# Polynomial attention: when the key-value sums are mixed, and the layout they are turned into

### What is the reference?

```python
def _L1_attn_ref(x, w_in, w_out, beta):          # D_MODEL 256, N_HEADS 16, D_HEAD 16, M = 11
    q, k, v = to_heads(split(x @ w_in.T))        # B = 2, S = 1024
    q = jnp.clip(q * scale, -1.0, 1.0)
    k = jnp.clip(k * scale, -1.0, 1.0)
    tq = _cheb_features(q, M)                    # T_0 .. T_10
    tk = _cheb_features(k, M)
    tq = tq * beta[None, :, None, None, :]
    kv = jnp.einsum('bhskm,bhsv->bhkmv', tk, v)
    out = jnp.einsum('bhsdm,bhdmv->bhsv', tq, kv)
    return out.transpose(0, 2, 1, 3).reshape(B, S, D_MODEL) @ w_out.T
```

### Which lines change?

The first batch's two halves and the second batch's two halves are mixed one at a time, after the products of pieces 3, 4, 5 and 6, each followed by the clip of the next piece; before, both halves of a batch were mixed in a row after pieces 4 and 6. `turn_sums(0)` and `turn_sums(1)` are split in the same way, after pieces 3 and 4. The clips of pieces 4, 5 and 6 move from between two products of the piece before to behind its mixing. The turned sums are kept in the order column, term (`c m`) instead of term, column (`m c`): the transposes write elements 11 apart, and the multiply reads terms 2 apart instead of 64.

```diff
-    turned_kv = a.take(4 * M * 32).rearrange("p (n m c) -> p n m c", n=4, m=M)
+    turned_kv = a.take(4 * M * 32).rearrange("p (n c m) -> p n c m", n=4, m=M)
...
                 for o in range(2):
-                    nc.vector.transpose(turned_kv[:, 2 * b + o, :, :].rearrange("p m c -> p (m c)"),
-                                        mem.ps[:, SUMS + 2 * b + o, 0:M * 32]).then_inc(sums_turned, 1)
-
-            def assemble(b):
+                    nc.vector.transpose(turned_kv[:, 2 * b + o, :, :].rearrange("p c m -> p m c"),
+                                        mem.ps[:, SUMS + 2 * b + o, 0:M * 32].rearrange("p (m c) -> p m c", m=M)).then_inc(sums_turned, 1)
+
+            def assemble(b, o):
...
-                for o in range(2):
-                    for first, n, x0 in ((0, len(EVENS), 0), (1, len(ODDS), len(EVENS) ** 2)):
...
-                        own = turned_kv[:, 2 * b + o, first:M:2, :].rearrange("p x c -> p c x")
...
+                for first, n, x0 in ((0, len(EVENS), 0), (1, len(ODDS), len(EVENS) ** 2)):
...
+                    own = turned_kv[:, 2 * b + o, :, first:M:2]
...
-                if 1 <= c < 6:
+                if 1 <= c < 3:
                     clip(c + 1)
                 product(c, 9)
...
-                if c == 4:
-                    turn_sums(0)
-                    turn_sums(1)
-                    assemble(0)
-                if c == 6:
-                    assemble(1)
-                    clip(7)
+                if 3 <= c < 7:
+                    if c < 5:
+                        turn_sums(c - 3)
+                    assemble((c - 3) // 2, (c - 3) % 2)
+                    clip(c + 1)
```

More of the change, by code:

```diff
@@ L1672, in assemble @@
+            def assemble(b, o):
                 block = mem.const[:, K_BLOCK:K_BLOCK + 32]
                 dve.wait_ge(sums_turned, 2 * b + 2)
-                for o in range(2):
-                    for first, n, x0 in ((0, len(EVENS), 0), (1, len(ODDS), len(EVENS) ** 2)):
-                        t = terms[:, 0:n * 32 * n].rearrange("p (y c x) -> p y c x", y=n, c=32)
-                        g = mix[:, o, x0:x0 + n * n].rearrange("p (y x) -> p y x", y=n)
-                        own = turned_kv[:, 2 * b + o, first:M:2, :].rearrange("p x c -> p c x")
[L1679 to L1684, removed]
+                for first, n, x0 in ((0, len(EVENS), 0), (1, len(ODDS), len(EVENS) ** 2)):
+                    t = terms[:, 0:n * 32 * n].rearrange("p (y c x) -> p y c x", y=n, c=32)
+                    g = mix[:, o, x0:x0 + n * n].rearrange("p (y x) -> p y x", y=n)
+                    own = turned_kv[:, 2 * b + o, :, first:M:2]
+                    link(nc.vector.tensor_tensor(t, g[:, :, None, :].broadcast_to([P, n, 32, n]),
+                                                 own[:, None, :, :].broadcast_to([P, n, 32, n]), ALU.mult))
+                    link(nc.vector.tensor_reduce(mixed_kv[:, first:M:2, :], t, AX.X, ALU.add))
+                nc.vector.tensor_tensor(kv[:, o, b, :, :], mixed_kv, block[:, None, :].broadcast_to([P, M, 32]),
+                                        ALU.mult).then_inc(kv_ready, 1)
+                dve.wait_ge(kv_ready, 2 * b + o + 1)
```

### What does the profiler show before the change?

The page is one execution under the profiler, slowest core; times in us unless marked ns, Lnnn a source line. Parts: engine busy times, 40 slices in busy tenths (PEclk is TensorE's granted clock), DMA queues, the critical chain, the costliest instruction groups (busy, mean ns, idle before and its releaser), DMA issues. The chain is left out here.

```text
span 1359.2 us, 22189 instructions
## 1 busy us (share of the span) xinstructions
PE 1231.1 (91%) x7596; PEld 745.6 (55%) x7597; DVE 708.6 (52%) x1392; ACT 504.6 (37%) x982; POOL 248.7 (18%) x258
## 2 busy tenths in 40 slices
PE   4989999999999988999963969939999999999996
PEld 2612333323333264555532323528999999999995
DVE  6797888868888236466648587561111111111111
ACT  2516777767777844133311643411111111111110
POOL 4030000000000002156635000001222222222221
PEclk9959999989999999999986979969999999999998
DMA  4645312330300041022225000646676666666661
GB/s 123 169 143 142 57 20 31 49 49 3 48 2 2 1 168 66 17 71 82 79 75 196 1 1 1 239 142 221 223 227 229 217 211 211 215 219 230 227 213 15
DMA packets 49870, 157.64 MB, mean 116 GB/s; under 512 B 7937, under 2 KB 30017, under 8 KB 43523
## 3 DMA queue, kind: packets, MB, share of 16 engines
q1 hardware_dynamic: 37798, 134.39, 30.7%
q0 software_dynamic: 12000, 22.30, 7.6%
HBM read 133.90 MB, written 23.67 MB: 116 GB/s over the span
## 5 line engine op out<-in xcount | busy, mean ns | idle before, releaser
L564 DVE TENSOR_REDUCE NM<-banks 128x1 f32<-128x1024 f32 x256 | 300.6, 1218 | 64.0 <-PE banks L610 63.3
L544 ACT ACTIVATE arena<-banks 128x512 f32<-128x512 f32 x512 | 266.6, 602 | 102.7 <-PE banks L641 100.7
L1446 PE MATMUL banks<-arena 128*128 128x128 f32 x2496 | 286.9, 276 | 1.7 <-DMA arena<-in_gu 1.7
L1446 PEld LDWEIGHTS banks<-arena 128*128 128x128 f32 x2496 | 283.7, 193 | 1.9 <-issue 1.9
L1472 PE MATMUL banks<-arena 128*128 x780 | 182.4, 381 | 2.8 <-DVE arena L1407 1.1
L1387 DVE TENSOR_TENSOR arena<-arena,banks 128x1024 f32<-128x1024 f32 x39 | 47.6, 1221 | 255.1 <-PE banks L1446 255.1
L610 PE MATMUL banks<-arena 96*128 96x512 bf16 x512 | 172.5, 411 | 4.8 <-ACT arena L349 2.8
L641 PE MATMUL banks<-arena 99*128 99x512 bf16 x512 | 154.4, 387 | 4.2 <-issue 2.9
L1472 PEld LDWEIGHTS banks<-arena 128*128 128x128 f32 x780 | 142.1, 190 | 22.0 <-issue 5.9
L650 PE MATMUL banks<-arena 128*32 128x512 f32 x1024 | 146.5, 612 | 0.0
L1144 POOL DMA_INDIRECT arena<-rows,next_ids x70 | 68.3, 976 | 344.8 <-DVE next_ids L1366 327.9
(11 more groups left out here) (188 smaller groups left out, 1166.9 us busy)
## 6 DMA issues: line engine op xcount, KB each, us to landing
arena<-in_gu SPq DMA_DIRECT2D x39, 2048.0 KB, 7.7
arena<-qk_parts SPq DMA_DIRECT2D x96, 128.0 KB, 6.1
arena<-in_dn SPq DMA_DIRECT2D x8, 1024.0 KB, 11.4
qk_parts<-arena SPq DMA_DIRECT2D x16, 384.0 KB, 3.0
arena<-in_w SPq DMA_DIRECT2D x1, 4608.0 KB, 18.5
rows<-xw SPq DMA_DIRECT2D x2, 2176.0 KB, 8.7
arena<-parts SPq DMA_DIRECT2D x8, 512.0 KB, 7.4
arena<-in_w SPq DMA_DIRECT2D x1, 2304.0 KB, 8.9
```

The source lines that it names most:

```text
L544: nc.scalar.activation(mem.e[:, u % 4, j * N:(j + 1) * N], mem.ps[:, pair_of(unit_mod(s, qb, u)).start + j, :], ACT.Exp).then_inc(exp_done, 1)
L564: nc.vector.tensor_reduce(mem.NM[:, qb, mb:mb + 1], mem.ps[:, pair, :], AX.XY, ALU.max, negate=True).then_inc(ms_free, 1)
L1446: ins = nc.tensor.matmul(at, mem.gu[:, p, k, f * P:(f + 1) * P], xgT[:, p, k, :], start=(k == 0), stop=(k == KD - 1))
```

### What were the times without the change?

| what | value |
| --- | --- |
| median of 3 runs | 1361.27 us (1360.77 to 1361.51) |
| profiled execution, its own time | 1361.13 us |
| its span in the trace | 1359.2 us |
| TensorE busy over the span | 1231.1 us (91%) |
| VectorE busy over the span | 708.6 us (52%) |
| 780 to 815 us: TensorE busy, VectorE busy, granted TensorE clock | 23.63 us, 28.55 us, 0.80 |
| 815 to 836 us: the same | 21.00 us, 15.48 us, 1.00 |
| 836 to 860 us: the same | 21.64 us, 14.73 us, 1.00 |

### Faster or slower?

The kernel now needs 0.72% less time.

| kernel | median of the runs | ratio to the kernel before | 95% interval |
| --- | --- | --- | --- |
| before (6 runs) | 1361.02 us (1358.91 to 1362.51) | | |
| changed (6 runs) | 1350.66 us (1347.03 to 1352.6) | 0.9928 | 0.9914 to 0.9942 |

The change made the kernel 0.72% faster, 9.8 us of 1361.02 us (7.9 to 11.7 by the interval). The profiled execution of the changed kernel took 1351.84 us, with a span of 1349.9 us.

A forecast was written before the change was run, and what follows sets the result against it. The prediction took VectorE's order of work to bound the end of the polynomial attention, with TensorE idle 10.8 us. Gains of 10.8 and 2.9 us, less about 2, gave 11.5 us: 1350 us, between 1347 and 1356.

The forecast's parts named there:

- VectorE can mix the first half before TensorE's sums end, so that the first product starts right behind them, worth 10.8 us: End of polynomial attention: first half mixed near 794 us, so the first product starts at 798.0 instead of 808.85, saving 10.8 us.
- TensorE, no longer idle, runs it in 9.7 us, worth 2.9 us more: First product behind the sums in polynomial attention: 9.7 us instead of 12.57 without the idle time, about 2.9 us saved.
- The multiply falls to about 1.35 and 0.98 us with its terms two apart, a half from 6.6 to 5.2 us: VectorE's mixing multiply: 2.15 to about 1.35 us for 1152 elements, 1.54 to 0.98 for 800; a half 6.6 to 5.2.
- The transposes may lose part of their 516 ns: VectorE's transposes of the sums: writing with gaps may make them slower than today's 516 ns; no size given.
- The tenfold transpose: Strongest way to end slower: scattering transposes at about 5 us each hold back both first products, near 1365 us; slower overall 0.03.
- About 2 us are given back at the end, by the wait of the last product: Last product: half, clip, two squares and ScalarE copy stand before it; wait grows from 1.78 to about 3.5 us.
- 5.5 us if the multiply does not speed up: Whole change: gain of only 5.5 us instead of 11.5 if the mixing multiply stays as slow as before.
- Mixing in halves between the pieces lets each half nearly hide: Later pieces: VectorE's four products of 1.22 us, half and clip take about TensorE's 13.4 us a piece, so halves nearly hide.
- the sum of 11.5 us: Total gain forecast for the end of the polynomial attention: 13.7 us less about 2 given back.

### Why was the prediction right?

Forecast: 1350 us, between 1347 and 1356. Measured: 1350.66 us, against 1361.02 us before.

**Main cause.** Before the change, TensorE finished the last key-value sums at 798.0 us and then stood idle for 10.82 us, because VectorE turned and mixed the sums of the first batch only after a clip that itself waited for those last sums, and after turning the second batch's sums too. Four rows of the kernel before show it: the end of the first batch's sums on TensorE (775.47 + 4.94 = 780.4 us), the clip with its wait, the four transposes and the end of the first half's mixing.

```profile
775.47 4.94 PE L1749 MATMUL banks<-arena,xw 128*32 128x352 f32 x64
...
798.10 1.29 DVE L1649 TENSOR_SCALAR arena<-banks 128x512 f32<-128x512 f32 x2 [2.52 <-PE banks L1749]
...
800.44 1.84 DVE L1667 STREAM_TRANSPOSE arena<-banks 128x352 f32<-128x352 f32 x4
...
808.27 0.52 DVE L1682 TENSOR_TENSOR arena<-arena,const 128x352 f32<-128x352 f32 x1
```

So the first batch's sums lay complete for 20 us before VectorE turned to them. Behind that idle time TensorE's granted clock was 0.50 for 4 us and 0.76 for the next 4, so that the product took 12.57 us in place of 9.67. The change mixes the first half ahead of the waits for the last sums: VectorE is done with it 3.5 us before TensorE needs it. The first product starts 17.01 us after the first query projection (800.80 - 783.79) in place of 27.89 us (808.85 - 780.96), and takes 9.67 us. That is 10.9 + 2.9 = 13.8 us, of which 11.84 us are left at the end of the last product: the stretch from the start of the first query projection to there fell from 78.49 to 66.65 us. With the new order and the old layout the wait is gone as well; with the new layout and the old order it is still 10.31 us. So the order removes the wait. By time the change is worth 9.8 us (7.9 to 11.7).

Point by point:

- *VectorE can mix the first half before TensorE's sums end, so that the first product starts right behind them, worth 10.8 us.* Right: 10.88 us, and the new order alone does it.
- *TensorE, no longer idle, runs it in 9.7 us, worth 2.9 us more.* Right, and by the reason given: with the kernel before left as it was and TensorE merely fed with unused matmuls in its wait, the product still started 28.0 us in, took 9.67 us at a granted clock of 1.00, and the stretch was 2.82 us shorter. The size belongs to that one trace, though: with the layout alone changed the product behind a wait of 10.31 us took 11.14 us, so that the clock's share was 1.5 us there.
- *The multiply falls to about 1.35 and 0.98 us with its terms two apart, a half from 6.6 to 5.2 us.* Right: 1.363 and 1.037 us, against 2.152 and 1.540 with the old layout, and a half takes 797.32 - 791.96 = 5.36 us. One premise is misread, without harm to the size: in the old layout the multiply reads every second term of 32 columns, so its neighbours lie 64 numbers apart and not 32. The Trainium skill, "SBUF — State Buffer", section on the DMA port swizzle, says that SBUF is read at full rate only where consecutive accesses hit the same 16-byte line at least twice. The trace agrees: neighbours two fp32 numbers apart do and take 1.363 us, neighbours 64 apart do not and take 2.152 us. The Trainium skill, "VectorE: DVE Perf Modes", section on the TRN2 errata, gives (N + 151) / 0.96 ns for an fp32 `tensor_tensor` add. By that formula an estimate for 1152 elements is 1357 ns and for 800 elements 991 ns, which the trace bears out for the multiply with the new layout (1363 and 1037 ns).
- *The transposes may lose part of their 516 ns.* They lost more than that wording suggests: 802 ns, over half as much again. Two pairs in the stretch cost 1.1 us more, of which nothing is seen at TensorE in the first pair, since VectorE was early. The tenfold transpose that the forecast named as the strongest way to end slower did not come.
- *About 2 us are given back at the end, by the wait of the last product.* Right in sum, 13.78 - 11.84 = 1.94 us. The waits of the last two products are 0.81 and 2.96 us, in place of one of 1.78 us; the forecast had put 3.5 us on the last one alone. The last wait has a plain size: no projection stands between the last two products, so TensorE has only 9.67 us of work there, while the clips on which they depend are 12.63 us apart on VectorE, and 12.63 - 9.67 = 2.96.
- *5.5 us if the multiply does not speed up.* The number came out, in part by luck: with the old layout and the new order the stretch was 5.74 us shorter, 6.1 us less of a gain than with both. Of these, 4.4 us are the later start of the last product, near the 4.2 us to which four halves longer by 1.3 us come, less 1.1 us for the faster transposes; and 1.7 us are the slow clock behind its wait, which the forecast did not have. By time that kernel took 1352.78 us against 1358.84 us, a gain of 4.9 to 10.6 us by the interval, which does not settle the size.
- *Mixing in halves between the pieces lets each half nearly hide.* Not needed for most of the gain: with both halves of a batch mixed in a row, but early, the kernel took 1349.9 us beside 1351.09 us for the changed kernel on the same chip, a difference inside the noise. In the traces the halves save 2.0 to 3.9 us of the stretch.

In the stretch from the first query projection to the end of the last product, the order alone saves 5.74 us, the layout alone 4.07 us, both 11.84 us. Both together save 2.0 us more than the two figures added; since the slow clock behind a wait moves single traces by 1.4 to 1.7 us, that excess is argued and not shown. What is shown is how the layout helps the order: with the short halves VectorE's round of four products, one half and a clip takes 12.4 to 12.6 us (13.7 us where a pair of transposes falls in it) beside TensorE's 13.2 us on a piece with its projection; with the long halves it takes 13.8 us without transposes, the last two products waited 3.96 and 2.41 us, and the clock fell behind both.

What stays open: the traces say 11.8 us (twice: 66.65 and 66.79 us against 78.49 us), the timed runs 9.8 us (7.9 to 11.7), and 8.8 us (6.3 to 11.4) on another chip. There is one trace of the kernel before, and its first product paid 2.9 us for the clock where a like wait cost the kernel with the layout alone changed 1.5 us; if that execution was a dear one, the usual gain is smaller by up to 1.4 us. The start of the stage also moved by 5 us between traces, and that scatter lies in the timed runs. In both traces of the changed kernel it came late (783.8 us, against 781.0 us before); whether that is chance is not shown. The six runs of the changed kernel spread from 1347.03 to 1352.6 us, so that the median came within 0.7 us of the forecast is in part luck; what the traces bear out is the sum of 11.5 us.

### What carries over to other kernels?

VectorE worked its instructions in the order of the program: the step whose inputs lay ready for 20 us waited for nothing of its own, but for every wait that stood ahead of it. Look for the longest idle time of the bottleneck engine, find the step that ended it, and move that step ahead of the waits that do not concern it; count the engine's clock behind the wait with the wait. Then see what the new order leaves as the next chain: here a layout that was worth little while the wait stood decided whether the rest of the work kept pace.

### What did the runs show of the hardware?

- The granted clock can fall behind short waits, and not by their length alone. It fell behind waits of 2.21, 2.41 and 3.96 us (0.57 to 0.63 over the next 4 us) and behind 10.31 us alike (0.62), but stayed at 1.00 behind waits of 1.78, 2.02, 2.96 and 3.10 us. With whole batches mixed in a row it fell behind all three waits of 2.21 us in two traces, and behind the 2.96 and 3.10 us in two traces of the changed kernel neither time. In these runs a product behind a wait of 2 to 4 us took either its usual time or 1.7 to 1.9 us more.
- A 32 x 32 block transpose from PSUM on VectorE that writes its elements 44 bytes apart took 769 to 802 ns for 128 x 352 numbers, against 514 to 522 ns when it wrote them in a row: 0.3 us for each, where the multiply that reads the result gains 0.5 to 0.8 us.
- One and the same program, up to the point where the kernels differ, reached the first query projection between 778.6 and 783.9 us in eight traces. With that scatter a gain of 2 us in a stage could be read from the trace of that stage and not from the medians of four to six runs.
